# In two of sixteen groups of a selective scan, POOL and ScalarE take over one product of VectorE

**Profiler page.** How to read it: one execution, slowest core, us unless ns; L and a number is a source line. 1 busy time by engine, 2 the same in 40 slices (tenths; PEclk the granted TensorE clock), 3 DMA queues, 4 the chain that set the end, 5 groups by cost and what they waited for, 6 DMA issues and landing times. The chain is left out here.

```text
span 26532.4 us, 286392 instructions
## 1 busy us (share of the span) xinstructions
PE 20971.1 (79%) x71163; PEld 10410.1 (39%) x71163; DVE 22040.7 (83%) x21737; ACT 13873.9 (52%) x17463; POOL 16574.7 (62%) x9444
## 2 busy tenths in 40 slices
PE   5888899776777777777777777777777788978879
PEld 2333344222333333333333333333333333575575
DVE  7777511888999999999999999999999982576676
ACT  4555522886444444444444444444444455556556
POOL 4666200003999999999999999999999850002003
PEclk9888999888999999999999999999999989988888
DMA  1000454778898898889888888988888882445435
GB/s 42 15 15 15 101 116 115 234 235 220 196 203 197 198 199 199 198 198 201 197 198 199 200 196 200 199 196 199 198 199 197 187 226 75 101 95 88 111 83 86
DMA packets 1974304, 4197.04 MB, mean 158 GB/s; under 512 B 650935, under 2 KB 924119, under 8 KB 1926010
## 3 DMA queue, kind: packets, MB, share of 16 engines
q1 hardware_dynamic: 1956442, 4097.79, 68.3%
q10 hardware_dynamic: 16384, 83.50, 1.0%
HBM read 3443.33 MB, written 737.53 MB: 158 GB/s over the span
## 5 line engine op out<-in xcount | busy, mean ns | idle before, releaser
L1603 POOL TENSOR_TENSOR scan_c_then_hc<-scan_h,scan_c_then_hc 128x784 f32<-128x784 f32 x6144 | 11229.6, 1851 | 645.2 <-DVE scan_h L1571 637.8
L1444 PE MATMUL scan_psY<-scan_c_then_hc,scan_ident 128*128 128x392 f32 x24576 | 8911.1, 495 | 3.3 <-ACT scan_y L1507 2.4
L1492 ACT ACTIVATE scan_da<-scan_dt,scan_at 128x784 f32<-128x784 f32 x4608 | 4341.5, 942 | 3808.5 <-DVE scan_h L1571 3804.4
L1571 DVE TENSOR_TENSOR_SCAN scan_h<-scan_da,scan_h,scan_psB 128x784 f32<-128x784 f32 x3456 | 6241.5, 1834 | 0.0
L1427 PE MATMUL scan_psB<-scan_brow,scan_sel 96*128 96x512 bf16 (+1 forms) x12288 | 2845.4, 334 | 3475.3 <-DVE scan_h L1571 3392.7
L1444 PEld LDWEIGHTS scan_psY<-scan_c_then_hc,scan_ident 128*128 128x128 f32 x24576 | 4369.3, 191 | 2868.1 <-issue 120.7
L1594 POOL TENSOR_TENSOR scan_b_then_db<-scan_u,scan_b_then_db 128x784 f32<-128x784 f32 x1536 | 2849.3, 1855 | 3716.0 <-ACT scan_b_then_db L1480 3716.0
L1552 DVE TENSOR_TENSOR scan_psB<-scan_u,scan_psB 128x784 f32<-128x784 f32 x4608 | 4292.0, 962 | 138.6 <-PE scan_psB L1427 130.4
L1427 PEld LDWEIGHTS scan_psB<-scan_brow,scan_sel 96*128 96x128 bf16 x12288 | 850.4, 98 | 6353.0 <-DVE scan_h L1571 5944.8
L2431 POOL TENSOR_TENSOR output_tiny<-output_bq 128x1 f32<-128x1 f32 x224 | 95.3, 426 | 4161.3 <-DVE output_h L2483 4161.3
L1480 ACT ACTIVATE scan_b_then_db<-scan_psB 128x784 f32<-128x784 f32 x1536 | 1266.0, 824 | 2480.7 <-PE scan_psB L1427 2480.7
(11 more groups left out here) (256 smaller groups left out, 28105.1 us busy)
## 6 DMA issues: line engine op xcount, KB each, us to landing
scan_c_then_hc<-bc_rows SPq DMA_DIRECT2D x3072, 784.0 KB, 9.0
scan_dt<-dt SPq DMA_DIRECT2D x384, 392.0 KB
scan_u<-u SPq DMA_DIRECT2D x384, 392.0 KB
dt<-dt_dt SPq DMA_DIRECT2D x96, 896.0 KB, 4.2
u<-dt_u SPq DMA_DIRECT2D x96, 896.0 KB, 5.8
spectrum_y<-first_step SPq DMA_DIRECT2D x64, 1218.0 KB
scan_brow<-b_rows SPq DMA_DIRECT2D x384, 147.0 KB
dt<-dt_dt SPq DMA_DIRECT2D x192, 224.0 KB, 4.8
```

Source lines behind the costliest of these rows:

```text
L1444: mm = pe.matmul(psY[:, half, 0:HC], ident[:], hc[:, i % CR, half * HC:half * HC + HC], start=n == 0 and not begun, stop=n == NS - 1)
L1492: act.activation(out, dt[d][:, t0:t0 + SC], ACT.Exp, bias=0.0, scale=at[d][:, n:n + 1]).then_inc(da_ready, 1)
L1571: dve.tensor_tensor_scan(h[:, n, way], decay[:, way], db[:, way], 0.0 if c == 0 else h[:, n, last:last + 1], ALU.mult, ALU.add).then_inc(h ...
L1603: pool.tensor_tensor(c, h[:, n], c, ALU.mult).then_inc(hc_ready, 1)
```

**Starting point.**

| | before |
|---|---|
| time, median of 3 runs | 26614.29 us |
| the profiled execution, its own time | 26534.48 us |
| its span | 26532.4 us |
| TensorE busy | 20971.1 us (79%) |
| VectorE (DVE) busy | 22040.7 us (83%) |
| ScalarE (ACT) busy | 13873.9 us (52%) |
| POOL busy | 16574.7 us (62%) |

**Reference program.**

```python
def step(h, inp):
    x_t, dt_t, B_t, C_t = inp
    dA = jnp.exp(dt_t[..., None] * A)
    h = dA * h + (dt_t * x_t)[..., None] * B_t[:, :, None, :]
    return (h, jnp.einsum('bkdn,bkn->bkd', h, C_t))
```

**Modification.** In groups 3 and 11 of each direction, ScalarE also copies B of the `SECOND` unit out of PSUM, to a new buffer `bsb2`, after the decay of the `FIRST` unit; POOL multiplies `bsb2` by u after it has multiplied the last two units of the group before by C; ScalarE writes that unit's decay into the PSUM slot that the copy has left; and VectorE skips its product and scans from `psB` (decay) and `bsb2`. The other fourteen groups stay.

```diff
+        bsb2 = p.sb("b_then_db_extra", [128, SC])
...
+        EVERY, EXTRA_AT = 8, 3
+        EXTRAS = G // EVERY
+
+        def extra(g):
+
+            return g % EVERY == EXTRA_AT
+
+        def extra_number(k, d, g):
+
+            return (2 * k + d) * EXTRAS + g // EVERY
+
         def multiplied(k, d, g, role):
 
-            return 3 * ((2 * k + d) * G + g) + {FIRST: 0, SECOND: 1, THIRD: 2}[role]
+            taken = sum(extra(e) for e in range(g))
+            own = {FIRST: 0, SECOND: 1, THIRD: 1 if extra(g) else 2}[role]
+            return (2 * k + d) * (3 * G - EXTRAS) + 3 * g - taken + own
...
+            def copy_b_extra(k, d, g, w):
+                act.wait_ge(b_ready, after(4 * copied(k, d, g) + 2))
+                act.wait_ge(h_ready, room((2 * k + d) * S + 4 * g + SECOND, 4 * EVERY))
+                act.activation(bsb2[:], psB[:, slot(w, SECOND), 0:SC], ACT.Copy).then_inc(bsb2_ready, 1)
+
             def decay(k, d, g, w, role):
...
-                if role == BY_POOL:
+                if role == SECOND and extra(g):
+                    act.wait_ge(bsb2_ready, after(extra_number(k, d, g)))
+                    out = psB[:, slot(w, SECOND), 0:SC]
+                elif role == BY_POOL:
...
                 decay(k, d, g, w, FIRST)
+                if extra(g):
+                    copy_b_extra(k, d, g, w)
                 decay(k, d, g, w, BY_POOL)
...
+                elif role == SECOND and extra(g):
+                    dve.wait_ge(dbsb2_ready, after(extra_number(k, d, g)))
+                    decay, db = ps, bsb2
...
                 times_b(k, d, g, w, FIRST)
-                times_b(k, d, g, w, SECOND)
+                if not extra(g):
+                    times_b(k, d, g, w, SECOND)
                 scan(k, d, g, w, FIRST)
...
+            def times_b_extra(k, d, g):
+                t0 = span(d, 4 * g // NS)
+                pool.wait_ge(bsb2_ready, after(extra_number(k, d, g)))
+                pool.tensor_tensor(bsb2[:], u[d][:, t0:t0 + SC], bsb2[:], ALU.mult).then_inc(dbsb2_ready, 1)
...
                 times_b(k, d, g)
-                for back in (2, 1, 0, -1):
+                for back in (2, 1):
+                    earlier(times_c, back)
+                if extra(g):
+                    times_b_extra(k, d, g)
+                for back in (0, -1):
                     earlier(times_c, back)
```

More of the change, by code:

```diff
@@ L1300, in scan_phase @@
         db_ready = p.sem("db_ready")
+        bsb2_ready = p.sem("bsb2_ready")
+        dbsb2_ready = p.sem("dbsb2_ready")
         h_ready = p.sem("h_ready")
@@ L1471, in _ @@
             act.sem_inc(bsb_ready, AHEAD)
+            act.sem_inc(bsb2_ready, AHEAD)
             act.sem_inc(y_copied, AHEAD)
@@ L1589, in _ @@
             pool.sem_inc(dbsb_ready, AHEAD)
+            pool.sem_inc(dbsb2_ready, AHEAD)
             def times_b(k, d, g):
```

**Forecast.** The prediction took VectorE to bound the scan stage. One product fewer in each of 192 groups, 0.87 us less lost overlap and hand-over, leaves 0.70 us a group, 134 us in all: 26,480 us, range 26,435 to 26,570.

**After the run.** The kernel now needs 0.6% less time.

| | before | after |
|---|---|---|
| median of three runs | 26614.29 us (26582.04 to 26618.5) | 26425.88 us (26417.33 to 26444.0) |
| ratio after/before | | 0.994, 95% interval 0.9926 to 0.9954 |
| the profiled execution: span | 26532.4 us | 26415.6 us |
| its scan stage, first scan's start to last scan's start | 14776.6 us | 14622.4 us |
| the rest of its span | 11755.8 us | 11793.2 us |

The kernel is 188 us faster by the medians. The scan stage is taken from the records of the scans. First before, then after; columns: line, engine, operation, output and inputs, count, duration in ns (minimum/median/maximum), first and last start in us, shape.

The account below looks back on a forecast made before the run.

Parts of the forecast that it names:

- VectorE sets the time: Scan stage: VectorE is the limit, busy 4964 of 5000 us, against POOL 4719, TensorE 3850 and ScalarE 2469.
- 0.70 us a group, 134 us in all: VectorE, 192 groups: a removed product frees 0.87 us, less 0.09 us overlap and 0.08 us hand-over.
- POOL's product comes 0.3 us early: Changed groups: POOL's extra product ends about 0.3 us before VectorE would reach the second unit's scan.
- 14010.9 less 14010.52: Changed group: VectorE reaches the second unit's scan near 14010.9; POOL's product for it ends near 14010.52.
- POOL is some 1.6 us behind and catches up in four of seven groups: After an extra product (1.85 us), POOL's lag is recovered from about half a microsecond of idle time a group.
- The way to the other side: POOL doesn't catch up; extra products come 1.85 us late, costing 221 us net: 26,835 us; chance of over 0.2% slower 0.05.

Follow-up runs that it names:

- the repeat: The changed kernel run again without edit, beside thirteen runs of the kernel before on the same chip: 26429.31 us, ratio 0.9941.

**Why the prediction was right in its mechanism, and short in its size.**

The main cause: in the scan stage VectorE is the full engine, and in two of every sixteen groups, groups 3 and 11, it makes one product less. In the median group 11 fell from 9.60 to 8.85 us and group 3 from 9.36 to 8.61 us; over the 192 groups that is 138 us of the 154 us that the stage lost. A kernel with ScalarE's copy and POOL's product added, but with VectorE's product kept, took 26575.9 us, against 26581.8 us before and 26429.3 us changed, on the same chip.

- "VectorE sets the time" was right: it was busy 4964 of 5000 us before and 4961 after, and the stage became shorter where its work did.
- "0.70 us a group, 134 us in all" was the term that was mis-sized. The forecast took 0.87 us for the product and gave back 0.17 us because the first scan must now wait for the product directly before it: 0.09 us of lost overlap and 0.08 us of hand-over, borrowed from a wait of POOL for VectorE. Measured, the step from that product to its scan grew from 0.87 to 0.99 us, so 0.12 us came back: the lost overlap of 0.09 us and a hand-over of 0.03 us, not 0.08. That alone would have made some 143 us; the 138 us measured are less chiefly because POOL's product came late in group 3 (3.6 us).
- The stage lost some 16 us more than the 138, in other groups. VectorE's wait for TensorE's copies of B fell by 15 us, from 130.4 to 115.4 us, which the forecast didn't have. Whether the change causes it stayed open: with the product kept, that wait was 105.2 us, and there is one trace of before.
- The time forecast, 26,480 us, was also counted down from a high sample. The three runs of before had a median of 26614.3 us, thirteen later ones 26581.8 us (26553.8 to 26620.5), and the first comparison shows 188 us where the repeat showed 152.5 us. The forecast's 134 us off the thirteen runs would have been 26,448 us; the measured medians are 26425.9 and 26429.3 us, both just under the range, whose lower end was 26,435 us. Of the 54 us between forecast and first result, 32.5 us are this sample and some 20 us the gain that was put too low.
- "POOL's product comes 0.3 us early" (its own terms, 14010.9 less 14010.52, give 0.4) held in group 11 and not in group 3. In group 11 it ended 0.41 us before its scan in the median; in group 3 only 0.11 us, and in 31 of 96 places the scan started late. The forecast had read one group of 9.60 us; the first four groups of a direction take 9.36 us, and before the change POOL idled 0.2 to 0.5 us in each of groups 1 to 3. The cost stayed small: 3.6 us in all, and with that product left out of POOL's work the time was the same within 5.3 us. That it stayed small was luck, as the forecast had not looked at group 3.
- "POOL is some 1.6 us behind and catches up in four of seven groups" held in the main. After group 11 the lag was 2.0 us: the next ordinary product ended 1.98 us before its reader, where 3.96 us were left before the change. POOL then made up some 0.6 us a group, not the 0.5 us of its idle time, so the two errors partly cancelled. It ran without a pause through three groups, and the first idle time ahead of a multiply came back in the fourth, at 14129.26 (timeline after the change). After group 3 it came back in the fifth group, at 14062.80, well ahead of the next moved product in group 11.

```profile
14123.51 1.85 POOL L1626 TENSOR_TENSOR scan_b_then_db<-scan_u,scan_b_then_db 128x784 f32<-128x784 f32 x1
14125.32 3.64 POOL L1640 TENSOR_TENSOR scan_c_then_hc<-scan_h,scan_c_then_hc 128x784 f32<-128x784 f32 x2
...
14129.26 3.64 POOL L1640 TENSOR_TENSOR scan_c_then_hc<-scan_h,scan_c_then_hc 128x784 f32<-128x784 f32 x2 [0.30 <-DVE scan_h L1601]
```

- The way to the other side, a POOL that doesn't catch up, is real, but lies beyond this change: with the product moved in four of sixteen groups POOL was busy 4978 of 5000 us, VectorE waited 99.5 us for it, and the time was 26433.2 us, no better than with two.

The Trainium skill, in "GPSIMD Engine Reference", section "Elementwise — side-by-side cycle accounting", measures a two-input add of fp32 at 1.96 times VectorE's time on GpSimd. The trace agrees for this product: 1.86 us on POOL and 0.96 us on VectorE, 1.9 times. By starts the price is higher still: a moved product freed 0.75 us on VectorE and took 1.81 us of POOL's time without a pause, and POOL's idle time is spent that fast.

**What to carry to other kernels.**

Moving work off a full engine pays by the time between starts that it frees there, even to an engine that needs twice as long, as long as the receiver has idle time in each period and its result has room before its reader. Count the receiver's work over the whole period before moving more: here two products in sixteen groups were paid from POOL's idle time, and four were not. Read the room ahead of the reader at every place where the moved work will stand: it was 0.41 us in group 11 and 0.11 us in group 3, and one group read for all hid that. Look also at what the moved instruction stood between: taking it out put a scan right behind the product that it reads, which cost 0.12 of the 0.87 us.

**What the runs showed of the hardware that was not expected.**

- VectorE starts an instruction that doesn't depend on the one before it about 0.09 us before that one's recorded end (a product of 0.96 us gives way after 0.87 us). A scan that waits for the result of the product directly before it starts about 0.03 us after that end (0.99 us), so the wait costs 0.12 us. Where VectorE waited for POOL's product, with four products moved, it also started about 0.03 us after that product's recorded end, while POOL's start after a scan that it waited for came 0.08 us behind the scan's end. The Trainium skill, in "VectorE: DVE Perf Modes", section "The DRAIN you can't avoid", reports of a chain of eight copies that a semaphore after each costs nothing extra; no run here has such a chain, and what is measured here is a scan that waits for the product directly before it.
- POOL's records overlap when it has no pause, so durations overstate its work. In the kernel with four moved products (timeline):

```profile
14102.33 7.46 POOL L1640 TENSOR_TENSOR scan_c_then_hc<-scan_h,scan_c_then_hc 128x784 f32<-128x784 f32 x4
...
14109.54 2.06 POOL L1626 TENSOR_TENSOR scan_b_then_db<-scan_u,scan_b_then_db 128x784 f32<-128x784 f32 x1
```

A single record is 2.06 us long there, but four multiplies start within 14109.54 - 14102.33 = 7.21 us, 1.80 us each. Where POOL has pauses its records last 1.85 us.

- The scan stage repeats within 1.4 us between two executions of the changed kernel, while the phases around it, which no change here touches, took 11755.8 us in the trace of before and 11833.6 us in that of the kernel with VectorE's product kept (26587.7 us of span less 14754.1). The scatter of the timed runs is of that size; its cause was not looked for.
